# One-hots of fetched rows: compared into 16-bit numbers by VectorE, widened to 32 bits by ScalarE

### What is the reference?

```python
def spmm(h):
    msg = h[src] * edge_w[:, None]
    agg = jax.ops.segment_sum(msg, dst, num_segments=N)
    return agg + self_w[:, None] * h
h = x @ W1 + b1
h = spmm(h)
h = jax.nn.relu((h - bn_mean) * jax.lax.rsqrt(bn_var + BN_EPS) * bn_gamma + bn_beta)
h = h @ W2 + b2
h = spmm(h)
```

### What does the change do?

The comparison now writes 16-bit numbers into a new ring of two groups, and reads the keys from a 16-bit copy that is made once per launch. ScalarE then copies each group into the 32-bit ring that TensorE reads, in its turn at steps 2, 6, 10 and 14 of 16. The wait for TensorE to have used a group moves from VectorE to ScalarE; VectorE waits for ScalarE's copy of the group but one before.

```diff
--- before.py
+++ after.py
@@ -154,6 +154,7 @@
         window_row, window_node = sb("window_row", [P, W_BLOCKS], I32), sb("window_node", [P, W_BLOCKS])
         node_s_bc = sb("node_s_bc", [P, S_TILES], BF16)
         lo_slots = sb("lo_slots", [P, S_TILES + AHEAD])
+        lo_slots_bf = sb("lo_slots_bf", [P, S_TILES + AHEAD], BF16)
         lo_turns = sb("lo_turns", [P, TURN + S_TILES], BF16)
 
         HALF_WORDS = max(CHUNK_LEN, NT * D)
@@ -1280,7 +1281,7 @@
                     link = Chain(dve, step)
                     for a in (s_hi, s_lo):
                         v.memset(a[:, E_COLS:], 0.0)
-                    v.memset(lo_slots[:, S_TILES:], EMPTY_KEY)
+                    v.memset(lo_slots_bf[:, S_TILES:], EMPTY_KEY)
                     link(v.memset(own_lo_bf[:, S_TILES:], EMPTY_KEY))
 
                     dve.wait_ge(keys_in, 16 * W_BLOCKS)
@@ -1302,6 +1303,7 @@
 
                     dve.wait_ge(lows_kept, BANKS)
                     link(v.tensor_single_scalar(no_edge[:, :], lo_slots[:, 0:S_TILES], NO_KEY / 2, ALU.is_ge))
+                    v.tensor_copy(lo_slots_bf[:, 0:S_TILES], lo_slots[:, 0:S_TILES])
                     v.scalar_tensor_tensor(own_lo_bf[:, 0:S_TILES], no_edge[:, :], -NO_KEY, lo_slots[:, 0:S_TILES], ALU.mult, ALU.add)
 
                 @block.scalar
@@ -1524,13 +1526,14 @@
                 fetched = [sem(f"fetched{k}") for k in range(TURN)]
                 index_in = [sem(f"index_in{h}") for h in range(2)]
                 row_go, arrived, spare_ready = sem("row_go"), sem("arrived"), sem("spare_ready")
-                row_hot_ready, summed, added = sem("row_hot_ready"), sem("summed"), sem("added")
+                row_compared, row_hot_ready, summed, added = sem("row_compared"), sem("row_hot_ready"), sem("summed"), sem("added")
                 HOTS = 4
                 HOT_GROUPS = HALF // HOTS
                 SUMS = 4
                 index_ring = tmp("index_ring", [P, 2, HALF], I32)
                 rows = tmp("rows", [P, TURN + 1, D])
                 hot = tmp("hot", [P, HOT_GROUPS, HOTS, P])
+                compared = tmp("compared", [P, HOT_GROUPS, HOTS, P], BF16)
                 block = ph.enter_context(nc.Block())
 
                 def sums_of(k):
@@ -1586,27 +1589,39 @@
 
                 @block.scalar
                 def _(act):
-                    def turn(i):
+                    def widen(g, b):
+
+                        act.wait_ge(row_compared, g + 1)
+                        need(act, summed, (g - 1) * HOTS)
+                        nc.scalar.copy(hot[:, b % HOT_GROUPS, :, :], compared[:, b % HOT_GROUPS, :, :]).then_inc(row_hot_ready, 1)
+
+                    def turn(i, edges=True):
                         for k in range(TURN):
-                            work.scalar_step(act, i, k)
+                            if edges:
+                                work.scalar_step(act, i, k)
+                            if k % HOTS == 2:
+                                widen(i * (TURN // HOTS) + k // HOTS + 1, k // HOTS + 1)
 
                     work.scalar_start(act)
+                    widen(0, 0)
                     turn(0)
                     with act.Fori(1, E_TURNS - 2) as i:
                         turn(i)
                     for i in range(E_TURNS - 2, E_TURNS):
                         turn(i)
                     work.scalar_end(act)
+                    with act.Fori(E_TURNS, S_TURNS - 1) as i:
+                        turn(i, edges=False)
 
                 @block.vector
                 def _(dve):
                     assert LAST_TILES == 1
 
                     def one_hots(g, b):
-                        need(dve, summed, (g - 1) * HOTS)
-                        nc.vector.tensor_tensor(hot[:, b % HOT_GROUPS, :, :], iota_bf[:, :].unsqueeze(1).to_broadcast([P, HOTS, P]),
-                                                lo_slots[:, bass.ds(g * HOTS, HOTS)].unsqueeze(2).to_broadcast([P, HOTS, P]),
-                                                ALU.is_equal).then_inc(row_hot_ready, 1)
+                        need(dve, row_hot_ready, g - 1)
+                        nc.vector.tensor_tensor(compared[:, b % HOT_GROUPS, :, :], iota_bf[:, :].unsqueeze(1).to_broadcast([P, HOTS, P]),
+                                                lo_slots_bf[:, bass.ds(g * HOTS, HOTS)].unsqueeze(2).to_broadcast([P, HOTS, P]),
+                                                ALU.is_equal).then_inc(row_compared, 1)
 
                     def add(t, k, node):
```

### Where does the old version spend its time?

One profiled execution on the slowest core, in us unless ns is written; L12 is line 12 of the kernel. 1 busy time (PEld: TensorE's weight loads), 2 busy tenths in 40 slices (PEclk: granted clock), 3 DMA queues, 4 the chain that ended last, 5 costly groups with the idle time before them and its releaser, 6 DMA issues. The chain is left out here.

```text
span 8622.1 us, 194808 instructions
## 1 busy us (share of the span) xinstructions
PE 6193.3 (72%) x37588; PEld 5028.1 (58%) x37589; DVE 5526.7 (64%) x15514; ACT 2622.8 (30%) x9043; POOL 6067.5 (70%) x6650
## 2 busy tenths in 40 slices
PE   6588888888857888888882665565566588826773
PEld 5455555555646777777782444444444477726663
DVE  7644444444446777888885555555555488898887
ACT  7411111111123344444441100000000055518884
POOL 6477777777766777777777577777777677726665
PEclk8688888899978888899996878888888799969997
DMA  1133333443333222222222333333333466615663
GB/s 49 45 105 103 107 104 106 107 108 107 106 86 98 56 57 58 57 58 58 56 57 66 110 113 114 114 113 114 113 114 113 137 168 168 167 47 151 165 164 90
DMA packets 1043673, 868.47 MB, mean 101 GB/s; under 512 B 188168, under 2 KB 936312, under 8 KB 1043624
## 3 DMA queue, kind: packets, MB, share of 16 engines
q0 software_dynamic: 179664, 437.87, 16.8%
q1 hardware_dynamic: 643032, 319.49, 14.2%
q10 hardware_dynamic: 220928, 110.57, 4.4%
HBM read 578.04 MB, written 287.84 MB: 100 GB/s over the span
## 5 line engine op out<-in xcount | busy, mean ns | idle before, releaser
L1575 POOL DMA_INDIRECT spmm_rows<-h_table,spmm_index_ring x3136 | 3110.7, 992 | 1032.6 <-issue 869.7
L1674 PE MATMUL bank<-spmm_rows,spmm_hot 128*128 x6660 | 1597.7, 332 | 729.6 <-SPq L1550 556.0
L1674 PEld LDWEIGHTS bank<-spmm_rows,spmm_hot 128*128 128x128 f32 x6660 | 1252.8, 226 | 1205.6 <-issue 1203.1
L1953 POOL DMA_INDIRECT kv_sorted<-expand_payload,expand_where_ring x1568 | 1504.1, 959 | 498.2 <-issue 421.0
L1974 PE MATMUL bank<-region_ab,expand_hot_t 128*128 x3336 | 1094.8, 485 | 798.9 <-DVE expand_hot_t L1991 798.5
L2007 DVE SCALAR_TENSOR_TENSOR expand_payload<-expand_payload,region_c,bank 128x256 f32 x1668 | 799.8, 480 | 900.5 <-SPq L1915 571.8
L1974 PEld LDWEIGHTS bank<-region_ab,expand_hot_t 128*128 128x128 f32 x3336 | 774.9, 244 | 976.0 <-issue 849.7
L1615 DVE TENSOR_TENSOR region_ab<-region_ab,bank 128x128 f32 x3330 | 945.2, 284 | 207.3 <-DVE region_ab L1615 205.2
L1607 DVE TENSOR_TENSOR spmm_hot<-iota_bf,lo_slots 128x512 f32<-128x512 bf16 x834 | 574.9, 689 | 641.7 <-PE bank L1674 587.6
L858 ACT COPY spmm_beside_next_slot<-bank 128x98 f32<-128x98 f32 x1568 | 379.0, 242 | 1169.2 <-PE bank L821 1139.7
L2144 POOL TENSOR_TENSOR score_terms<-score_q_sb,score_k_rows 128x512 f32<-128x512 f32 x420 | 528.9, 1270 | 240.0 <-ACT score_q_sb L2092 212.8
(11 more groups left out here) (358 smaller groups left out, 11921.0 us busy)
## 6 DMA issues: line engine op xcount, KB each, us to landing
score_k_rows<-kv_sorted SPq DMA_DIRECT2D x420, 288.0 KB
mix_mixed<-kv_sorted SPq DMA_DIRECT2D x420, 256.0 KB
spmm_beside_attr_sb<-in_edge_attr_dram ACTq DMA_DIRECT2D x390, 256.0 KB
spmm_rows<-h_table,spmm_index_ring POOLq DMA_INDIRECT x3136
kv_sorted<-expand_payload,expand_where_ring POOLq DMA_INDIRECT x1568
kv_sorted<-spmm_beside_blank SPq DMA_DIRECT2D x1, 15232.0 KB
kv_sorted<-spmm_beside_blank SPq DMA_DIRECT2D x98, 136.0 KB
h_table<-region_ab SPq DMA_DIRECT2D x28, 448.0 KB, 3.0
```

The source lines that it names most:

```text
L1575: nc.gpsimd.indirect_dma_start(rows[:, k, :], None, table, bass.IndirectOffsetOnAxis(ap=index_ring[:, h, k % HALF:k % HALF + 1], axis=0)). ...
L1674: last = nc.tensor.matmul(sums_of(k), hot[:, k // HOTS % HOT_GROUPS, k % HOTS, :], tile_of(rows, place[k % HALF]), start=True, stop=True)
L1953: nc.gpsimd.indirect_dma_start(kv_sorted, bass.IndirectOffsetOnAxis(ap=where_ring[:, h, k % HALF:k % HALF + 1], axis=0), payload[:, k, 0:R ...
```

### What were the times without the change?

| | us |
|---|---|
| time, median of 3 runs (8630.44 to 8647.96) | 8635.49 |
| time of the profiled execution | 8623.63 |
| its span | 8622.1 |
| GpSimd busy | 6067.5 (70%) |
| TensorE matmul busy | 6193.3 (72%) |
| VectorE busy | 5526.7 (64%) |
| ScalarE busy | 2622.8 (30%) |

### Did it help?

Run time stayed within half a per cent, down by 0.23%.

The kernel after the change takes 8612.83 us (median of 7 runs, 8604.60 to 8624.01), that of before 8635.49 us: a ratio of 0.9977, with a 95% interval of 0.9968 to 0.9986. It is faster by some 23 us, a quarter of a per cent, where no change was forecast. The two profiled executions differ less than the medians (8622.84 us after, 8623.63 us before: the one is among its kernel's slowest, the other faster than all seven timed runs of its kernel), so the traces are read by stage.

What follows compares the result with a forecast made beforehand. GpSimd issuing row fetches was taken to bound both sparse products (4143 us), with TensorE waiting for rows. 8635 plus about 10 us for ScalarE's copies, a little back from sums, gave 8640 us, 8 times in 10 between 8590 and 8695.

Steps and rivals of the forecast that it cites:

- the comparison gets no shorter: VectorE's one-hot comparison in both sparse products: about 690 ns again for 512 elements, since one key is repeated 128 times.
- the rival of a faster comparison: VectorE's comparison runs at double rate, some 350 ns; fetches held less, some 50 us off, 8585 us; faster given 0.27.
- the change takes nothing off that path: GpSimd's row-fetch issuing in both sparse products, 4143 us, stays as it is unless the comparison gets shorter.
- the same hold on GpSimd: With the comparison still about 690 ns, a GpSimd fetch starting inside one still takes 1.15 us; no gain.
- 450 held fetches: Fetches of both products starting inside a one-hot comparison, 834 x 0.69 / 1.28, each costing an extra 0.16 us.
- the loss by ScalarE: Second product: new copies delay running-count copies, a tenth of 417 groups by 0.7 us, 29 us; about 10 us surfaces.
- a little back from sums: First product: sums no longer wait behind a comparison, giving a little back from 8635 + 10, to 8640 us.

### Why was the prediction wrong: the fetches are held by when VectorE's comparisons run, not only by how long?

The forecast was no change, 8640 us, and the kernel became 23 us faster (8612.83 against 8635.49, ratio 0.9977, interval 0.9968 to 0.9986).

**The main cause.** Fewer row fetches are held in the first of the two sparse products. GpSimd's issuing of 1568 row fetches sets that product's length, and a fetch that starts while VectorE runs a comparison with both operands in SBUF takes about 1.12 us instead of 0.942. Before the change VectorE waited for finished tiles of TensorE ahead of its comparison of the one-hots. The change moves that wait to ScalarE's copy: VectorE compares ahead of time and waits ahead of the sums instead (475.7 us there, where it was 587.6 ahead of the comparison), so its comparisons fall at other moments between the fetches. The first product's fetches that start inside one go from 467 to 385, the holding from 86.9 to 68.9 us and the product from 2057.7 to 2039.2 us. With the change in the first product alone the kernel was 25 us faster (8608.02), in the second alone not measurably (0.9993, interval 0.9984 to 1.0002).

That holding sets the length was shown by taking one operand of the old comparison from PSUM, with its wait in its old place and its 687 ns unchanged: none of 217 fetches inside it was held, the product was 53.6 us shorter for 54.2 us less of holding, and the kernel took 8580.30 us, 49 us less. In the eight profiled executions, of the two kernels and of six variants, the first product's length less its holding is 1968.0 to 1971.4 us each time.

Which collisions went is less simple than a common release of the fetches and the comparison of the one-hots. That part is there: of the fetches that TensorE let go, 34 started inside that comparison before and 5 after, 8.7 and 0.8 us of holding. But compared ahead of time it meets other fetches, and its total falls by 3.4 us only. The other 14.6 of the 18.0 us lie in the other work's comparisons, whose waits were not touched. With one operand in PSUM they fell as well, by 22.3 us, with no wait moved. Why they meet fewer fetches is not shown.

**Right: the comparison gets no shorter.** 16-bit operands with a key repeated along the innermost axis were forecast at about 690 ns; they took 687 (689 before), and 687 with 32-bit keys and results in the same place. The Trainium skill (Vector Engine (DVE) Microarchitecture Reference, section 5.1, Performance modes) reports that a two-source operation with 2-byte operands runs at one element per cycle when one input reads a single element 16 times; the trace agrees for 128 repeats, as 512 results take the same 687 ns in 16 bits and in 32. So the rival of a faster comparison, 8585 us, did not come about.

**Wrong: "the change takes nothing off that path" and "the same hold on GpSimd".** The forecast held that GpSimd's issuing of fetches is the path, and that a comparison of unchanged duration leaves this path as it is. This step failed. It took the hold as a fixed toll that depends on the comparison's duration. The number of fetches that start inside also depends on when VectorE runs its comparisons, and so a moved wait changed the toll at equal durations, by 18.0 us in the first product. A ring of four groups of 32-bit one-hots, with no 16-bit numbers and no ScalarE, gave VectorE the same freedom and shortened the first product to 2040.4 us (8616.83 us in all). The estimate also left out the other work's comparisons, which held more of the first product's fetches (288 starts, 55.0 us) than the one-hots' did (179 starts, 31.9 us). For the one-hots it reckoned with 450 held fetches in the two products, and 345 were; its 0.16 us for one is what 1.15 us has over the mean of 0.99, which has the held fetches in it, and over the 0.942 us of a free one the hold was about 0.18.

**Mis-sized: the loss by ScalarE.** 29 us of TensorE's time were forecast for copies of the running counts delayed by the new copies. In a burst of the second product the new copy (0.63 us) lay in the gap of some 0.8 us that ScalarE had between two copies of the running counts. Of TensorE's waits in the second product (us, times, longest),

```profile
PE bank L1689 <- SPq L1553: 284.0, 154, 37.6
PE bank L1689 <- DVE region_ab L1630: 27.2, 16, 3.1
PE bank L822 <- ACT spmm_beside_next_slot L859: 4.8, 14, 2.0
```

4.8 us in 14 waits are for the running counts; before the change the same view has no such wait. The step forecast the right place and six times the size.

**Missed: "a little back from sums" in the first product.** TensorE was to win a little there because the sums no longer wait behind a comparison. TensorE's waits for the sums there, before and after:

```profile
PE bank L1674 <- DVE region_ab L1615: 113.6, 69, 2.5
```

```profile
PE bank L1689 <- DVE region_ab L1630: 117.5, 72, 2.7
```

Nothing came back by that way.

**Left open.** With the whole change but the old wait kept on VectorE as well, 473 fetches of the first product started inside a comparison again, and the product took 2052.8 us, as the cause demands; yet the kernel took 8620.56 us, 13 us less than before, of which the trace of the first product shows 5, and its ratio (0.9979, interval 0.9970 to 0.9988) cannot be told from that of the whole change. So moving the wait is shown to cut the holding by the traces, and not by this time; something else in the change may be worth some microseconds. In the second product the profiled execution after the change is 14.8 us longer (2091.7 against 2076.9 us), so that the two profiled executions differ by 0.8 us in all, while the medians differ by 23. Holding makes up 7.8 of the 14.8 us (65.5 to 73.3 us, although 365 and 366 fetches start inside); the rest is not explained. Nor is it clear that the change causes this: where the second product's code was that of before and only the first product's operand lay in PSUM, the second took 2083.0 us with 71.2 us of holding, and with the change in the second product alone 2080.9 with 71.5, and no loss of time. So the first product's 18 us less of holding are most of the 23 us in size, but the times cannot be added up stage by stage.

### What carries over to other kernels?

Where GpSimd issues indirect DMAs without pause, look at what VectorE runs with two operands in SBUF at the moment each one starts: an operation off the critical path can hold the engine that is on it. One operand in PSUM took the hold away at the same duration, for 49 us in one product; letting the comparison run ahead of its old wait gave 18 us there, most of it in other operations of the same engine that then ran at other moments. A change that leaves every duration as it was can still move the time by what its waits line up.

### What did the runs show of the hardware?

- A fetch that starts inside a comparison with two operands in SBUF took 1.12 us (one-hots) or 1.13 us (the other work) on average in the first product before the change, against 0.942 elsewhere; with one operand in PSUM 0.941. The Trainium skill (SBUF — State Buffer, Who interferes with whom) states that a VectorE instruction with two SBUF inputs contends with a GpSimd instruction that reads SBUF, which agrees. The same section of the Trainium skill infers that such an instruction does not stall the making of descriptors; for the issuing of these indirect fetches, which read their row numbers from SBUF, the measurement says otherwise.
- The hold is one-sided here: before the change, 674 comparisons of the one-hots that started during a fetch took 688 ns, the other 160 took 694. The Trainium skill (SBUF — State Buffer, SBUF: two separate sides) states that whichever starts first takes the shared port pair for its whole instruction and the other fully blocks; these comparisons took no longer.
- ScalarE's copy of 512 numbers from SBUF to SBUF took 621 ns from 16 bits and from 32, a little more than the 586 ns of the same width from PSUM.
